# Softmax denominators from a ones column in the values, and vector-engine side results taken half a slot later

**Profiler page.** How to read it: one execution, slowest core, us unless ns; L and a number is a source line. 1 busy time by engine, 2 the same in 40 slices (tenths; PEclk the granted TensorE clock), 3 DMA queues, 4 the chain that set the end, 5 groups by cost and what they waited for, 6 DMA issues and landing times.

```text
span 1399.5 us, 26773 instructions
## 1 busy us (share of the span) xinstructions
PE 1278.8 (91%) x7585; PEld 993.8 (71%) x7585; DVE 987.7 (71%) x2255; ACT 996.8 (71%) x2012; POOL 660.8 (47%) x593
## 2 busy tenths in 40 slices
PE   6768887888888899999999999999999999999994
PEld 4435554555555587888888888888888888888873
DVE  3715677766767587677777787777777777777772
ACT  3458787778766255567777787887777877777762
POOL 5610143244325430012655566666656666666662
PEclk9958999999989599999999999999999999999997
DMA  2057777777885114413545455555545545555512
GB/s 73 12 186 260 260 266 245 265 268 252 280 288 180 47 41 131 121 56 97 130 99 129 96 145 144 140 135 136 141 125 142 142 133 137 143 144 144 142 14 55
DMA packets 180147, 208.00 MB, mean 149 GB/s; under 512 B 13553, under 2 KB 143600, under 8 KB 179952
## 3 DMA queue, kind: packets, MB, share of 16 engines
q1 hardware_dynamic: 159152, 191.98, 42.7%
q0 software_dynamic: 20928, 15.22, 7.2%
HBM read 135.55 MB, written 73.13 MB: 149 GB/s over the span
## 4 chain that ended last, share of the span: by engine, by line
PE 72%; ACT 8%; DVE 6%; issue 6%; POOL 4%; DMA 2%; SPq 1%; DVEq 0%; ACTq 0%; POOLq 0%
PE bank L1093 12%; PE bank L1095 12%; PE bank L1094 12%; PE bank L1112 6%; PE bank L1113 6%; PE bank L1114 6%; ACT probs L1272 3%; PE bank L1021 2%; PE bank L1011 2%; ACT pos_out L1261 2%; PE bank L985 2%; DMA pos_scores<-pos_out 1%; PE bank L947 1%; PE bank L1076 1%; PE bank L1084 1%
## 5 line engine op out<-in xcount | busy, mean ns | idle before, releaser
L1680 DVE TENSOR_TENSOR g_lo<-bank,g_hi 128x512 fp32r<-128x512 f32 (+2 forms) x415 | 281.8, 679 | 153.2 <-ACT g_hi L1344 147.3
L1344 ACT CAST g_hi<-bank 128x512 fp32r<-128x512 f32 (+2 forms) x415 | 240.3, 579 | 194.9 <-DVE bank L1724 192.6
L1724 DVE TENSOR_TENSOR bank<-act_a,bank 128x512 f32<-128x512 f32 (+2 forms) x415 | 283.3, 683 | 34.5 <-PE bank L1095 11.6
L1369 ACT ACTIVATE act_a<-bank 128x512 f32<-128x512 f32 (+2 forms) x415 | 245.5, 592 | 28.8 <-PE bank L1095 21.1
L799 POOL DMA_INDIRECT token_sums<-y_rows,row_id x124 | 194.3, 1567 | 55.1 <-issue 34.4
L1095 PE MATMUL bank<-x_hi,lo_hnT 128*128 128x512 f32 (+1 forms) x550 | 217.4, 395 | 0.0
L1112 PE MATMUL bank<-g_hi,hi 128*128 128x512 f32 (+3 forms) x495 | 175.7, 355 | 6.6 <-DVE g_lo L1680 6.5
L1113 PE MATMUL bank<-g_lo,hi 128*128 128x512 f32 (+3 forms) x495 | 175.7, 355 | 0.0
L1114 PE MATMUL bank<-g_hi,lo 128*128 128x512 f32 (+3 forms) x495 | 174.8, 353 | 0.0
L1272 ACT ACTIVATE probs<-score,least 128x374 f32<-128x374 f32 x192 | 118.5, 618 | 63.5 <-DVE least L1565 48.0
L742 POOL TENSOR_TENSOR lo<-raw,hi 128x768 fp32r<-128x768 f32 (+2 forms) x120 | 154.2, 1374 | 18.6 <-ACT hi L1252 18.6
(11 more groups left out here) (255 smaller groups left out, 2694.4 us busy)
## 6 DMA issues: line engine op xcount, KB each, us to landing
raw<-in_ffn_w SPq DMA_DIRECT2D x78, 682.5 KB
pos_scores<-pos_out SPq DMA_DIRECT2D x96, 512.0 KB, 4.6
pos_in<-pos_scores SPq DMA_DIRECT2D x192, 187.0 KB, 3.9
raw<-in_ffn_w SPq DMA_DIRECT2D x39, 640.0 KB
xe<-dispatched_x SPq DMA_DIRECT2D x23, 288.0 KB, 2.8
dispatched_x<-pad_rows SPq DMA_DIRECT2D x16, 144.0 KB, 1.9
xe<-dispatched_x SPq DMA_DIRECT2D x16, 144.0 KB, 2.2
token_sums<-y_rows,row_id POOLq DMA_INDIRECT x124
```

Source lines behind the costliest of these rows:

```text
L1344: nc.scalar.copy(g_hi[0:rows, buf, 0:w], bank[3 + buf][0:rows, 0:w]).then_inc(g_hi_ready, 1)
L1369: f(act_a[0:rows, buf, 0:w], bank[buf][0:rows, 0:w], ACT.Silu).then_inc(silu_ready, 1)
L1680: v.tensor_tensor(g_lo[0:rows, buf, 0:w], bank[3 + buf][0:rows, 0:w], g_hi[0:rows, buf, 0:w].bitcast(F32), ALU.subtract).then_inc(g_lo_rea ...
L1724: v.tensor_tensor(bank[3 + buf][0:rows, 0:w], act_a[0:rows, buf, 0:w], bank[3 + buf][0:rows, 0:w], ALU.mult).then_inc(product_ready, 1)
```

**Starting point.**

- time, median of 3 runs: 1401.59 us (1401.44 to 1403.95)
- profiled execution, its own time: 1401.25 us
- span of its trace: 1399.5 us
- busy over the span: TensorE 91%, VectorE 71%, ScalarE 71%, GpSimd 47%
- busy in 250 to 300 us (attention): TensorE 42.38 us, VectorE 35.07 us, ScalarE 38.76 us
- granted clock of TensorE there: 0.97 of full speed
- DMA there: 0.77 of the engines' time, 261 GB/s

**Reference program.**

```python
content = jnp.einsum('bhqd,bhkd->bhqk', q + bias_u, k)
pos_score = _rel_shift(jnp.einsum('bhqd,hpd->bhqp', q + bias_v, p))
attn = jax.nn.softmax((content + pos_score) * scale, axis=-1)   # 8 heads of 16
out = jnp.einsum('bhqk,bhkd->bhqd', attn, v)
out = out.transpose(0, 2, 1, 3).reshape(B, S, D) @ Wo.T + bo
return x + out
...
gate_out = x @ gate_w + routing_bias
top_v, top_i = jax.lax.top_k(gate_out, K)                       # K = 4 of 16 experts
```

**Change tried.** The separate sums go. Column 16 of each head's 32 columns in `v_pad` is set to 1, so that row 16 of each head's 32 rows in the product of probabilities and values is the sum of the probabilities. "rb" now multiplies the copied output `oT` with `head_sum`, which spreads that row over the head's 32 rows; VectorE takes the reciprocal of the bank in place (128 x 384) and multiplies `oT` with it. The exponential no longer accumulates, and "rt", its copy and the reciprocal of 24 columns are left out. VectorE takes the result of every side job at half slot `2 * slot + 2`, behind the scores of the next slot; jobs of place 0 were taken half a slot earlier. "v" moves from slot 11 to slot 6, "x2t", "gate" and "count" to later places, some stacks to others; the parts of "count" lie closer together. ScalarE casts `hi_qu` and `hi_k` in slot 5 instead of 6, and GpSimd takes their low parts ahead of the inverse root.

```diff
...
-        jobs += [(2, 0, "rt", 0), (3, 0, "rb", 0), (4, 0, "rb", 1), (5, 0, "wo", 0), (6, 1, "x2t", 0), (7, 0, "gate", 0),
-                 (9, 0, "count", 0)]
+        jobs += [(3, 0, "rb", 0), (4, 0, "rb", 1), (5, 0, "wo", 0), (7, 0, "x2t", 0), (8, 0, "gate", 0),
+                 (10, 0, "count", 0)]
-        jobs += [(0, 0, "q", 0), (0, 1, "k", 0), (1, 1, "sqv", 0), (4, 1, "sqv", 1), (7, 1, "sqv", 2), (8, 0, "sk", 0),
-                 (8, 1, "sk", 1), (9, 1, "squ", 0), (10, 0, "squ", 1), (10, 1, "sqv", 3), (11, 0, "v", 0), (11, 1, "sk", 2)]
+        jobs += [(0, 0, "q", 0), (0, 1, "k", 0), (1, 1, "sqv", 0), (4, 1, "sqv", 1), (7, 1, "sqv", 2), (6, 1, "sk", 0),
+                 (8, 1, "sk", 1), (9, 0, "squ", 0), (9, 1, "squ", 1), (10, 1, "sqv", 3), (6, 0, "v", 0), (11, 1, "sk", 2)]
-PARTS_AT = {"gate": (0, 1, 2), "count": (0, 2, 4), "wo": (0, 2)}
-LAST_JOBS = 3
+PARTS_AT = {"gate": (0, 1, 2), "count": (0, 1, 1), "wo": (0, 2)}
-DVE_PER_BATCH = 26
+DVE_PER_BATCH = 28
...
-        head_rows = sb("head_rows", [NH, 2, P])
+        head_sum = sb("head_sum", [P, P])
...
-        rowsum = sb("rowsum", [P, UNITS])
-        inv_rowsum = sb("inv_rowsum", [P, UNITS])
-        inv_T = sb("inv_T", [NH, TP])
...
-        inv_ready, oT_copied = sem("inv_ready"), sem("oT_copied")
+        oT_copied = sem("oT_copied")
...
-            step.did(g.affine_select(out=head_rows[:, :, :], in_=ones[0:NH, :].unsqueeze(1).to_broadcast([NH, 2, P]), compare_op=ALU.is_ge,
-                                     fill=0.0, base=0, pattern=[[P, 2], [1, P]], channel_multiplier=-HP))
+            step.did(g.affine_select(out=head_sum[:, :].rearrange("p (i c) -> p i c", i=QUAD),
+                                     in_=ones[:, :].rearrange("p (i c) -> p i c", i=QUAD), compare_op=ALU.is_equal, fill=0.0,
+                                     base=-HD, pattern=[[-HP, QUAD], [0, HP]], channel_multiplier=1))
+
+            step.did(g.memset(v_pad[:, :, :, HD:HD + 1], 1.0))
-            step.did(g.affine_select(out=head_rows[:, :, :], in_=head_rows[:, :, :], compare_op=ALU.is_ge, fill=0.0, base=HP - 1,
-                                     pattern=[[-P, 2], [-1, P]], channel_multiplier=HP))
...
+                if nxt:
+                    split(hi_ready, 3 * b + 5, t_qu, hi_qu, lo_qu, TP)
+                    split(hi_ready, 3 * b + 6, t_k, hi_k, lo_k, TP)
-                    split(hi_ready, 3 * b + 5, t_qu, hi_qu, lo_qu, TP)
-                    split(hi_ready, 3 * b + 6, t_k, hi_k, lo_k, TP)
...
-                elif name == "rt":
-                    pe.wait_ge(inv_ready, b)
-                    for t in range(NT):
-                        ins = tr(mi[0:NH, t * P:(t + 1) * P], inv_rowsum[:, t * NH:(t + 1) * NH], ident[:])
-                    ins = mm(mi[:, 0:TP], head_rows[:, j, :], inv_T[:, :], start=True, stop=True)
+                    pe.wait_ge(oT_copied, 2 * b - 1 + j)
+                    ins = mm(mi[:, 0:TP], head_sum[:, :], oT[:, j, :], start=True, stop=True)
...
-                        pe.wait_ge(misc_free, jobs_before(b) - LAST_JOBS)
+                        pe.wait_ge(misc_free, jobs_before(b) - (2 if isinstance(b, int) and b <= 1 else 3))
...
-                quad, t, e, pair = duo(n)
-                if n == 0 and i == 0:
-                    wait(act, inv_ready, b)
-                col, k = t * NH + 2 * pair + i, 2 * (n % 2) + i
-                f(probs[:, k, 0:T], score[n % 2][:, i, :], ACT.Exp, bias=least[:, k:k + 1], scale=-1.0,
-                  accum_out=rowsum[:, col:col + 1]).then_inc(probs_ready, 1)
+                k = 2 * (n % 2) + i
+                f(probs[:, k, 0:T], score[n % 2][:, i, :], ACT.Exp, bias=least[:, k:k + 1], scale=-1.0).then_inc(probs_ready, 1)
...
-                    if nxt and n == 6:
+                    if nxt and n == 5:
...
-                if name not in ("v", "rt", "rb", "wo", "gate", "count"):
+                if name not in ("v", "rb", "wo", "gate", "count"):
...
-                elif (name, part) == ("rt", 0):
-                    v.tensor_copy(inv_T[:, :], mi[0:NH, 0:TP]).then_inc(misc_free, 1)
-                    dve.wait_ge(oT_copied, 2 * b - 1 + j)
+                    step.did(v.reciprocal(mi[:, 0:TP], mi[:, 0:TP]))
+                    step.settle()
...
-                            if 2 * slot + behind + 1 + later == half:
+                            if 2 * slot + 2 + later == half:
...
-                    if n == 0 and prev:
-                        dve.wait_ge(probs_ready, UNITS * b)
-                        v.reciprocal(inv_rowsum[:, :], rowsum[:, :]).then_inc(inv_ready, 1)
...
```

**After the run.** New time over old: 1.0199, so slower.

The changed kernel takes 1428.84 us (median, 1424.22 to 1433.1) against 1401.51 us before: 1.0199 times as long, with a 95% interval of 1.0156 to 1.0242. It is 27 us slower. The span of the profiled execution is 1431.3 us; that execution took 1433.1 us, the longest of the four.

The account below looks back on a forecast made before the run. No engine was full: VectorE stops for TensorE's side results, then TensorE lacks scores. A net gain of 1.1 us a batch, 8 us over seven, plus about 2 us in batch 0, gave 1391.5 us; predicted 1391, range 1372 to 1405.

Parts of the forecast that it names:

- The price of the reciprocal: VectorE, slots 4 to 7: each 128x384 reciprocal estimated at 2.35 us, from 5.7 ns a column between 3 and 24 columns.
- Slots 0 to 3: Denominators' transposes, copy and wait leave (1.75 us), accumulator reads too (0.7 us): a gain of about 2.5 us a batch.
- Slots 8 to 11: Stops on gate, count and v go, but all of count falls in slot 11: a gain of about 0.4 us.
- Slots 4 to 7: Stop before h2 mostly goes, two wide reciprocals come in; by VectorE's own work 18.2 us, a loss of 1.8 us.
- the stop before h2: VectorE's dearest stop, in slots 4 to 7, 2.30 us idle before the change; it was mostly to go.
- the slower case: Reciprocal 3.2 us each, held bank 7 stalls TensorE throughout: about 1 us lost a batch, 1407 us; chance of slower 0.24.
- The second batch: Counted among seven batches alike, each with a net gain of 1.1 us, 8 us over the seven.
- The first batch: Batch 0, with no reciprocals and fewer accumulator reads, was to gain about 2 us.
- a copy's price: If each wide reciprocal costs a copy's 0.55 us, the batch gains some 4 us; time near 1370 us.

**Why the prediction was wrong.**

The prediction was 1391 us, a gain of 10 us; measured were 1428.8 us, a loss of 27 us. The main cause is the reciprocal of 128x384 that VectorE takes in bank 7 twice a batch. With a copy of the same shape in its place, so that the division is left out, the kernel took 1386.5 us, 42 us less than the change, and 0.8% less than the kernel before. The rest of the change, taken together, is a gain. (A batch has 12 slots, each for two heads and 128 query rows.)

- **The price of the reciprocal, right within a tenth.** It was put at 2.35 us by a line through 3 columns (0.18 us) and 24 columns (0.299 us). It measured 2.57 us, 6.3 ns a column from 24 to 384 columns; a copy of that tile in the same place took 0.56 us. The Trainium skill, on the page "VectorE: DVE Perf Modes", section "First, the fixed hardware budget", says that the reciprocal is an iterative divide with a repeat count. The trace fits in so far as the reciprocal took 2.57 us where the copy took 0.56; no run here shows the repeats, and that section of the Trainium skill states no time for a column.
- **Slots 0 to 3, right.** The transposed reciprocals and the accumulator reads were to give 2.5 us a batch. The stretch went from 14.36 to 11.73 us in the mean of the loop's four turns, 2.6 us less.
- **Slots 8 to 11, right in the mean.** 0.4 us were forecast, 0.27 us came in the mean of four turns. Nearly all of it is one turn (16.16 to 14.91 us), the one in which the kernel before has a granted clock of 0.89 there; in the other three its clock is 1.00 there and the change is at most 0.2 us either way.
- **Slots 4 to 7, the step that failed.** The two reciprocals were set against the stop before h2 (the sum of attention output and input), which was mostly to go, and the slots were summed by VectorE's own work: 5.0, 5.0, 4.8 and 3.4 us, 18.2 in all, a loss of 1.8. In the turn read they took 5.42, 6.63, 6.12 and 3.64 us, 21.81 in all, a loss of 5.4 (4.8 in the mean of four turns). VectorE's work did not set the time: in slots 4 to 6 it was busy for 13.46 of 18.17 us and waited for TensorE for nearly all the rest. The prediction named the held bank as a cost, but put its stall only into the slower case, at 1 us a batch and 1407 us; the loop's batch became 1.9 us longer in the mean (46.40 to 48.31), where 1.1 us less was forecast. That is 3.0 us a batch; over seven batches, an estimate, 21 of the 37 us by which the forecast missed. Three things came with the reciprocals:
  1. TensorE runs its side jobs in order through one bank. It waited 2.24 us for the bank at the first reciprocal and 1.39 us at the second; with the copy 0.23 us and not at all.
  2. ScalarE, too, runs in order: it stood 2.60 us at the copy of the next stack, and only behind that copies the output that the second spreading product reads. So that product came late, and VectorE waited 1.01 us for it (with the copy 0.28).
  3. The granted clock of TensorE fell. In slots 4 to 6 it was 1.00 before, 0.81 after and 1.00 with the copy. It did not fall at once: the products right behind the 2.24 us stop still ran at 1.00, and from 308 to 310 us and from 314 to 317 us it was 0.50. The twelve products with Wo stand in the second of these and took 2.93 us, with the copy 1.60. This is how the stop before h2 survived: 2.30 us before, 2.54 after, 1.03 with the copy.

  With the copy these three slots took 11.92 us, against 18.17. Of the 6.25 us between them VectorE is busy for 4.0 more, the two reciprocals' longer time. Seen from TensorE, with the same 88 instructions in both, 2.97 us are longer matmuls (13.68 against 10.71 us busy) and 3.28 us are idle time.
- **Bank or engine? Both.** With the sums first copied to SBUF, the bank freed and the reciprocal taken there, the kernel took 1412.4 us, although VectorE then works 0.55 us more each time. So at least some 16 of the 42 us go with the bank; the other 26, by which it is slower than the kernel with the copy in place of the reciprocal, go with VectorE's time, which keeps the copies of the probabilities from TensorE (a stop of 1.37 us there, and a clock of 0.79 in slots 4 to 6).
- **The handover, left out of the sum.** Side jobs of the last batch run inside the first expert pass, one slot in each step. From the first expert input to the last row index the kernel before took 26.0 us, the changed one 36.8. With the new schedule alone it was 35.0, with the new denominators alone 25.0, with the whole change and the copy 31.9: the new schedule goes with 6 to 11 us there, which was not foreseen. Part of it is work that came ahead of the first expert input before; in the changed kernel the second reciprocal stands behind it, 2.57 us of this stretch. That a result taken later costs a whole step of the expert pass is argued from the code, not shown.
- **The second batch, taken as like the others.** It became 8.1 us longer (44.58 to 52.69). In slots 4 to 7 that is 4.5 us, as in the loop. In slots 0 to 3 it is 3.0 us (14.05 to 17.07), and this is not the reciprocal: with the copy they took 17.75 us. ScalarE stood there for a store of position scores, with the copy for 3.24 us. With the schedule alone (14.08) and with the reciprocal outside the bank (12.49) the stretch was not longer; why stays open. The first batch was forecast 2 us shorter and became 1.3 us shorter.

```profile
147.99 0.58 ACT L1256 COPY pos_out<-bank 128x511 f32<-128x511 f32 x1 [2.41 <-DMA pos_scores<-pos_out]
```

- **The later half slot and the moved jobs, a gain.** Alone they gave 1392.5 us against 1399.5 (ratio 0.9966, 0.9941 to 0.9992), the first expert input 16.6 us earlier, less the 9 us of the handover. The new denominators alone gave 1449.0 us. The two effects do not add: -7 and +50 us would make +43, the two together made +27, and with the later half slot the scores go ahead of the reciprocal, without it behind.
- **What a shorter batch gives back.** The prediction put a copy's price at a gain of some 4 us a batch and a time near 1370 us. With the copy, the four batches of the loop gained that (41.7 to 42.4 us, 4.2 less in the mean), but the time was 1386.5 us: the second batch took 47.30 us (before: 44.58), the handover 5.9 us more, and the seventh batch 50.95 us (before: 50.10). The chain of waits there, of the kernel with the copy, stands at a store of position scores, which ScalarE waits for before it writes the next (start, length, step):

```profile
377.70 5.41 DMA pos_scores<-pos_out
383.19 0.06 ACT pos_out L1256
```

The weights of the shared expert are loaded in that batch as well (issued from 357.8 us on, the batch from 356.4 to 407.3). So an attention without the wide reciprocal still waits for the DMA there, and gains less than its loop promises. How much a lighter DMA would give was not tried.

**What to carry to other kernels.**

Invert before spreading, as the kernel before does: a reciprocal over the spread 384 columns took 2.57 us, over 24 columns 0.299 us. When an engine's work in a stretch is added up, look at what it waits for as well. Ask of each longer operation which buffer it holds and which in-order engines have their next job in that buffer; here 2.0 us more of VectorE, sixteen times, became 42 us. And where work is delayed by a slot, look at the end of the loop, where slots are not the short ones of the steady state.

**What the runs showed of the hardware.**

The wide reciprocal takes 2.57 us in PSUM in place and 2.55 us in SBUF: where it reads makes 0.02 us of difference.

TensorE's granted clock can fall to its lower level, 1.2 GHz (0.50), in a busy stretch with short stops. In the changed kernel's slots 4 to 6, with 4.5 us of 18.2 idle and no stop over 2.24 us, it was 0.81 in the mean: two products took 1.62 us behind the 2.24 us stop that took 0.91 ahead of it, though the products between these two still ran at full clock.

The length of the stop alone does not tell whether it falls. With the reciprocal in SBUF the clock was 0.79 with stops of at most 1.37 us and 2.3 of 15.9 us idle. In the kernel before, with a stop of 2.15 us and 2.8 of 12.0 us idle, it stayed at 1.00 in these slots, and fell to 0.50 some 9 us later (316 to 319 us), behind stops of 0.92 and 0.34 us. In the loop's other turns the same kernel's clock fell in slot 7 (0.79 and 0.72 there) or nowhere in slots 4 to 11 (1.00). What decides it is not shown here.
